# Edge sort of a four-layer graph network: 80 of the 400 record scatters put between the first two aggregation passes

### What does this kernel compute?

```python
edge_index = stack([src, dst])
h = relu(layernorm(x)); x = x + L0(h)   # agg = segment_sum(h[src], dst); two matmuls, batch norms
h = relu(layernorm(x)); x = x + L1(h)   # a_in  = segment_sum((h@W_in)[src]*w, dst)
                                        # a_out = segment_sum((h@W_out)[dst]*w2, src); gates
h = relu(layernorm(x)); x = x + L2(h)   # agg = segment_sum(h[dst]*w, src); two matmuls, batch norms
h = relu(layernorm(x)); x = x + L3(h)   # edge MLP on [h[dst], h[src]-h[dst]], mean over dst
```

### What does the change do?

The scatters are cut into halves of ten with three staging buffers in place of two. Eight halves go out before the placing loop, 24 in it (three for every 50 columns), and the last 80 scatters (`LATE`) are issued by GpSimd after the gathers of pass 0, from a copy of their records. The load of the parts moves behind the table store of layer 1; VectorE merges them between the iterations of pass 1, in pieces of 110 chunks, and ScalarE clears the second sum array in pass 1. In the sort, the sum over the 25 blocks is made by 25 matmuls with the identity (`rank`) in place of one VectorE reduction, and the running sum reads its ones from PSUM.

```diff
-            scatter_stage(0)
-            with pool.Fori(1, NORM_AT + 1) as i:
-                scatter_stage(i)
-
+            for h in range(PRE_H):
+                scatter_half(h, h % STB)
+            with pool.Fori(0, PIT) as i:
+                for m in range(STB):
+                    h = PRE_H + m
+                    scatter_half((i, h // STB + 1, h), h % STB)
             pool.wait_ge(order_ready, 2)
             clear(0)
-            with pool.Fori(NORM_AT + 1, SIT) as i:
-                scatter_stage(i)
             table_ready(0)
             gathers(0, table, rowsbuf)
 
-            pool.wait_ge(rec_loaded, 16 * SPLIT)
-            for k in range(SPLIT - 1):
-                nc.gpsimd.tensor_tensor(recs[1][:, :, :], recs[1][:, :, :], part[k], ALU.add).then_inc(merged, 1)
-                pool.wait_ge(merged, k + 1)
-            clear(1)
+            pool.wait_ge(late_saved, 1)
+            pool.sem_inc(stages_begun, 1)
+            for k in range(LATE):
+                col = HALVES * SC + k
+                pool.wait_ge(sc_done[col % SPLIT], 16 * (col // SPLIT))
+                pool.sem_inc(stages_begun, 1)
+                scatter(col, late_slot[:, k:k + 1], late_rec[:, k, :])
...
-            with act.Fori(NORM_AT, SIT) as i:
+            with act.Fori(0, PIT) as i:
                 for k in range(COLS):
-                    if k in (0, COLS // 2):
-                        stage_half(i, 1 if k else 0)
-                    weigh((i - NORM_AT) * COLS + k, k // RING, k % RING)
+                    if k in STAGE_AT:
+                        m = STAGE_AT.index(k)
+                        stage_half(i, (PRE_H + m) % STB, PRE_H + m)
+                    weigh(i * COLS + k, k // RING, k % RING)
...
-            stage_rest(1)
+            stage_rest(1, 1, GITS // 2)
+            act.wait_ge(merged, SPLIT - 1)
+            nc.scalar.copy(agg_flat[1], TTm[:, 2 * N:2 * N + 1].to_broadcast([P, NB * S])).then_inc(sums_zero, 1)
+            stage_rest(1, GITS // 2)
...
-                link(V.tensor_tensor_scan(run.rearrange(flat), ones[0:EP, 0:1].to_broadcast([EP, NB * EC]),
+                link(V.tensor_tensor_scan(run.rearrange(flat), ps[2][0:EP, 0:1].to_broadcast([EP, NB * EC]),
                                           mask.rearrange(flat), 0.0, ALU.mult, ALU.add))
...
-                link(V.tensor_reduce(pos, run.rearrange("p b c -> p c b"), AX.X, ALU.add))
-
-                link(V.tensor_copy(ti, pos))
+                src = wait_filled(dve, f"rank{o}", 0)
+                V.tensor_copy(ti, src[0:EP, 0:EC]).then_inc(emptied[bank(f"rank{o}", 0)], 1)
...
-            sum_range(1, 0, FOLD_AT)
+            def merge(k):
+
+                dve.wait_ge(rec_loaded, 16 * SPLIT)
+                if k:
+                    dve.wait_ge(merged, k)
+                for c in range(0, CHUNKS, MERGE):
+                    cs = slice(c, c + MERGE)
+                    last = V.tensor_tensor(recs[1][:, cs, :], recs[1][:, cs, :], part[k][:, cs, :], ALU.add)
+                last.then_inc(merged, 1)
+
+            sum_range(1, 0, FOLD_AT - SPLIT + 1)
+            sum_between(1, [lambda k=k: merge(k) for k in range(SPLIT - 1)], FOLD_AT - SPLIT + 1)
...
+            def rank(o, turn):
+
+                dst = take_bank(f"rank{o}", 0)
+                for b in range(NB):
+                    pe.wait_ge(ranked, turn * NB + b + 1)
+                    last = mm(dst[0:EP, 0:EC], ident[0:EP, 0:EP], run[:, b, :], start=(b == 0), stop=(b == NB - 1))
+                done(last, f"rank{o}", 0)
```

More of the change, by code:

```diff
@@ L28 @@
 ITERS = (GROUPS + NB - 1) // SP_IT
+MERGE = 110
 HALF_U = (GROUPS + NB - 1) // 2
@@ L43 @@
 SC = 10
-SIT = EC // (2 * SC)
-NORM_AT = 4
 SPLIT = 5
+STB = 3
+PRE_H = 8
 RING = 5
-PIT = SIT - NORM_AT
+PIT = 8
 ROUNDS = EC // (PIT * RING)
 COLS = ROUNDS * RING
+STAGE_AT = (0, 17, 34)
+HALVES = PRE_H + STB * PIT
+LATE = EC - HALVES * SC
 FIELDS = 7
 PARTS = FIELDS - 2
-assert PIT * COLS == EC
+assert PIT * COLS == EC and SC % SPLIT == 0 and LATE % SPLIT == 0
 MID = N // 2
@@ L152, in gnn_kernel @@
         weight_col = acc[:, wcol0:wcol0 + NB]
+        late_slot = acc[0:EP, wcol0 + NB:wcol0 + NB + LATE].bitcast(i32)
+        late_rec = acc[0:EP, wcol0 + NB + LATE:wcol0 + NB + 5 * LATE].rearrange("p (c r) -> p c r", r=4)
         rows0 = 2 * 3 * NP - 2 * RING_G * S
@@ L162, in gnn_kernel @@
         free_tab = [t[:, PAIRS:PAIRS + GROUPS] for t in row_b]
-        assert wcol0 + NB <= tab0 and tab0 + 2 * PAIRS <= rows0
+        assert wcol0 + NB + 5 * LATE <= tab0 and tab0 + 2 * PAIRS + STB * SC * 4 <= rows0 and tab0 + 2 * PAIRS <= rows0
         assert NB * S + (SPLIT - 1) * 4 * CHUNKS <= tab0
@@ L200, in gnn_kernel @@
         node_tab = sb("node_tab", [1, PAIRS], i32)
+        sst_idx = sb("sst_idx", [EP, STB * SC], i32)
         sel_col = sb("sel_col", [P, 2, 4], f32)
@@ L227, in gnn_kernel @@
         blkf = Hm[0:EP, 6 * EC:6 * EC + EC // 2].bitcast(f16)
-        pos = Hm[0:EP, 7 * EC:8 * EC]
         slot = TTm[0:EP, 0:EC]
@@ L261, in gnn_kernel @@
         assert srt0 + 7 * NB + 2 <= g0
-        sst_idx = oh[0:EP, 0:1, 0:2 * SC].bitcast(i32).rearrange("p a c -> p (a c)")
-        sst_rec = oh[0:EP, 1:3, :].rearrange("p a c -> p (a c)")[:, 0:2 * SC * 4].rearrange(
-            "p (c r) -> p c r", r=4)
+        sst0 = tab0 + 2 * PAIRS
+        sst_rec = acc[0:EP, sst0:sst0 + STB * SC * 4].rearrange("p (c r) -> p c r", r=4)
         part = [acc[:, NB * S + k * 4 * CHUNKS:NB * S + (k + 1) * 4 * CHUNKS].rearrange("p (c r) -> p c r", r=4)
@@ L358, in gnn_kernel @@
         order_ready = sem("order_ready")
-        sc_staged = sems("sc_staged", 2)
+        sc_staged = sems("sc_staged", STB)
+        late_saved = sem("late_saved")
+        ranked = sem("ranked")
         sc_done = sems("sc_done", SPLIT)
@@ L384, in gnn_kernel @@
         sums_clear = sem("sums_clear")
+        sums_zero = sem("sums_zero")
         last_clear = sem("last_clear")
@@ L429, in gnn_kernel @@
             plan(f"table{o}", 2, [PARTS])
+            plan(f"rank{o}", 1, [3 + o])
         plan("turn_i0", 1, (6,))
@@ L499, in gnn_kernel @@
         PASSES = [(0, None, 0), (0, 1, 0), (1, 2, 1), (1, 1, 0), (0, None, 0)]
-        ORDER = ["count1", "table1", "count0", "table0", "turn_i0", "pick_i0", "T0", "z0", "up0", "down0", "back0", "T1", "turn1", "fold1",
+        ORDER = ["count1", "table1", "rank1", "count0", "table0", "rank0", "turn_i0", "pick_i0", "T0", "z0", "up0", "down0", "back0", "T1", "turn1", "fold1",
                  "locs1", "turn_i1", "pick_i1", "weights1", "in1", "weights2", "out1", "gates1", "back1", "T2", "z2", "up2", "down2", "back2", "T3", "q3", "p3", "down3", "back3"]
@@ L560, in _ @@
             store_table(0)
[L562 to L565, removed]
             relay(0)
@@ L574, in _ @@
             store_table(1)
+            for k in range(SPLIT):
+                sp.wait_ge(sc_done[k], 16 * (EC // SPLIT))
+                sp.dma_start(recs[1][:, :, :] if k == 0 else part[k - 1],
+                             recs_dram[k].rearrange("(p c) r -> p c r", p=P)).then_inc(rec_loaded, 16)
             relay(1)
@@ L659, in _, with scatter, scatter_half @@
             nc.gpsimd.tensor_copy(identb[:, :], ident[:, :]).then_inc(consts, 1)
[L661 to L675, removed]
+            def scatter(col, index, rec):
+                k = col % SPLIT
+                pool.indirect_dma_start(
+                    out=recs_dram[k], out_offset=bass.IndirectOffsetOnAxis(ap=index, axis=0), in_=rec,
+                    in_offset=None).then_inc(sc_done[k], 16)
+            def scatter_half(h, q):
+                pool.wait_ge(sc_staged[q], (h - q) // STB + 1 if isinstance(h, int) else h[0] + h[1])
+                pool.sem_inc(stages_begun, 1)
+                for k in range(SC):
+                    per = SC // SPLIT
+                    if not isinstance(h, int):
+                        pool.wait_ge(sc_done[k % SPLIT], h[0] * (16 * per * STB) + 16 * (h[2] * per + k // SPLIT))
+                        pool.sem_inc(stages_begun, 1)
+                    elif h * SC + k >= SPLIT:
+                        pool.wait_ge(sc_done[k % SPLIT], 16 * (h * per + k // SPLIT))
+                        pool.sem_inc(stages_begun, 1)
+                    s = q * SC + k
+                    scatter(k, sst_idx[:, s:s + 1], sst_rec[:, s, :])
             def gather_pair(i, j, src, dst):
@@ L760, in _, with stage_half @@
         def _(act):
-            def stage_half(i, q):
-                uses = 2 * SC // SPLIT
-                if not isinstance(i, int) or i > 0:
+            def stage_half(h, q, first):
+                per = SC // SPLIT
+                if not isinstance(h, int):
                     for k in range(SPLIT):
-                        act.wait_ge(sc_done[k], i * (16 * uses) + (0 if q else -8 * uses))
-                c0 = i * (2 * SC) + q * SC
+                        act.wait_ge(sc_done[k], h * (16 * per * STB) + 16 * per * (first - STB + 1))
```

(54 more changed lines are left out.)

### What did one profiled run look like?

How to read it: one execution, slowest core, us unless ns; L and a number is a source line. 1 busy time by engine, 2 the same in 40 slices (tenths; PEclk the granted TensorE clock), 3 DMA queues, 4 the chain that set the end, 5 groups by cost and what they waited for, 6 DMA issues and landing times.

```text
span 3840.7 us, 58269 instructions
## 1 busy us (share of the span) xinstructions
PE 2849.3 (74%) x12446; PEld 1948.5 (51%) x12447; DVE 2218.7 (58%) x6362; ACT 1190.0 (31%) x3212; POOL 2474.7 (64%) x2435
## 2 busy tenths in 40 slices
PE   0058888766667757666689977766666799999999
PEld 0024444444444434444467754344444348999996
DVE  8758888644433455444544444644444557888884
ACT  0067777300001430000000001400000537777773
POOL 1887777777776067777777774177777017666662
PEclk9999999877778878777789988877777899999999
DMA  3010000333332033333333332233333027777774
GB/s 100 1 36 2 2 2 2 94 104 105 104 105 71 22 111 105 105 105 104 107 103 102 102 104 59 70 104 105 104 105 102 5 104 216 212 215 212 213 213 134
DMA packets 168061, 381.67 MB, mean 99 GB/s; under 512 B 53423, under 2 KB 77974, under 8 KB 168011
## 3 DMA queue, kind: packets, MB, share of 16 engines
q0 software_dynamic: 123264, 322.26, 29.7%
q1 hardware_dynamic: 44747, 58.81, 4.7%
HBM read 352.65 MB, written 27.82 MB: 99 GB/s over the span
## 4 chain that ended last, share of the span: by engine, by line
PE 43%; issue 19%; POOL 15%; DMA 11%; DVE 8%; DVEq 1%; ACT 1%; ACTq 0%; POOLq 0%; SPq 0%
PE psum L1767 16%; PE psum L2032 9%; POOL acc L682 8%; POOL recs L672 7%; DMA acc<-table,stg_idx 6%; PE psum L2020 5%; DMA recs<-oh 5%; PE psum L1788 4%; PE psum L1942 4%; PE psum L1989 1%; DVEq L478 1%; DVE acc L1236 1%; DVE oh L1225 1%; DVE bst L1298 1%; PE psum L1973 1%
## 5 line engine op out<-in xcount | busy, mean ns | idle before, releaser
L682 POOL DMA_INDIRECT acc<-table,stg_idx x1568 | 1488.1, 949 | 507.0 <-issue 441.9
L1767 PE MATMUL psum<-acc,oh 128*128 x3520 | 1223.1, 499 | 579.6 <-SPq L548 234.0
L1767 PEld LDWEIGHTS psum<-acc,oh 128*128 128x128 f32 x3520 | 815.3, 247 | 968.6 <-issue 837.5
L1236 DVE TENSOR_TENSOR acc<-acc,psum 128x257 f32 (+1 forms) x880 | 371.1, 422 | 875.0 <-PE psum L1767 867.4
L829 ACT CAST stg_idx<-rec 128x2 int32 (+1 forms) x784 | 149.0, 193 | 1773.4 <-PE psum L1767 1749.9
L672 POOL DMA_INDIRECT recs<-oh x400 | 519.2, 1298 | 194.3 <-issue 191.5
L749 POOL DMA_INDIRECT TT<-qtable,stg_row x440 | 416.6, 947 | 189.6 <-issue 168.4
L1837 PE MATMUL psum<-H 125*128 125x440 bf16 x2000 | 410.7, 369 | 140.1 <-ACT H L781 139.9
L1227 DVE TENSOR_SCALAR oh<-iota,stg_lw 128x128 f32<-128x128 f32 x1320 | 403.8, 363 | 136.6 <-issue 136.5
L2032 PEld LDWEIGHTS psum<-oh,TT 128*128 128x128 f32 x3520 | 426.5, 191 | 20.2 <-issue 0.9
L2032 PE MATMUL psum<-oh,TT 128*128 128x128 f32 x3520 | 428.1, 275 | 0.6 <-ACT TT L1008 0.5
(11 more groups left out here) (224 smaller groups left out, 2482.4 us busy)
## 6 DMA issues: line engine op xcount, KB each, us to landing
acc<-table,stg_idx POOLq DMA_INDIRECT x1568
table<-H SPq DMA_DIRECT2D x12, 640.0 KB
TT<-loc_dram SPq DMA_DIRECT2D x22, 320.0 KB, 5.1
TT<-qtable,stg_row POOLq DMA_INDIRECT x440
Wm<-loc_dram SPq DMA_DIRECT2D x22, 320.0 KB, 4.8
recs<-oh POOLq DMA_INDIRECT x400, 2.6
qtable<-H SPq DMA_DIRECT2D x24, 256.0 KB, 2.0
recs<-H SPq DMA_DIRECT2D x5, 880.0 KB, 11.8
```

Of the source, the lines that this page charges most:

```text
L682: pool.indirect_dma_start(out=dst[:, c, 0:D], out_offset=None, in_=src, in_offset=bass.IndirectOffsetOnAxis(ap=stg_idx[:, c:c + 1], axis=0 ...
L1236: V.tensor_tensor(at, at, sum_bank(j)[:, 0:w], ALU.add).then_inc(added, 1)
L1767: last = mm(sum_bank(j)[:, 0:w], oh[:, 2 * j + k, :], rows_flat[:, ds(start[j] + k * S, w)], start=(k == 0), stop=(k == 1))
```

### How fast was the old version?

| | us |
|---|---|
| median of 3 runs | 3838.19 (3836.47 to 3840.56) |
| the profiled execution, its own time | 3842.47 |
| its span in the profile | 3840.7 |
| first and last start of a scatter | 78.3, 723.3 |
| busy: PE / DVE / ACT / POOL | 2849.3 / 2218.7 / 1190.0 / 2474.7 |
| mean granted TensorE clock, share of full | 0.867 |

### What did the forecast say?

GpSimd's scatters were taken to bound up to the first gather, with TensorE the placing loop's next bound. 102 us won before the gather, less some 4 us of costs, made net 98 us: 3740 us, range 3712 to 3768.

### Did it help?

Run time went down by 3.2%.

The changed kernel takes 3715.57 us (3711.29 to 3719.41, 4 runs) against 3838.15 us, a ratio of 0.968 (95% interval 0.9663 to 0.9697): 122.6 us faster. The prediction was 3740 us, range 3712 to 3768. The profiled execution took 3714.93 us, with a span of 3712.0 us and a granted clock of 0.857.

A forecast was written before the change was run, and what follows sets the result against it.

The forecast's parts named there:

- the scatters set the end: Before the first gather: GpSimd's scatters bound the placing loop, 20 per 25 columns at 1.51 us each, 484 us in all.
- only part of the 121 us can be won in the loop: Placing loop: 80 scatters of 1.51 us leave it, 121 us, not all won because the placing is the next bound.
- this bound is TensorE at 1.03 us a column: Placing loop: five products a column keep TensorE busy 1.03 us; estimated 1.05 us a column, 420 us for the loop.
- the loop begins at 187 us: Start of placing loop: 187 against 222.4 us, from 60 scatters needed, not 70, and a 16.9 us reduction less per sort.
- the late scatters fit into GpSimd's idle time between the passes: Between passes 0 and 1: 121 us of scatters fit 113.0 us idle plus near 19 us freed, costing nothing.
- pass 1 pays some 4 us: Pass 1: merges on VectorE, the clear on ScalarE and the record loads cost some 4 us together.
- strongest way to the other side: Late scatters overrun the gap, sums run cold in the sorts, merges stall gathers: all given back, 3850 us; slower 0.02.

### Why was the prediction right, and where it was off?

The kernel takes 3715.6 us against 3838.2, 122.6 us less; 98 were predicted. The main cause is that 80 of the 400 scatters no longer stand ahead of the first gather, on a GpSimd queue that set the end there. With the 80 put back ahead of it, and nothing else changed, the first gather came 108.7 us later (718.2 against 609.5 us) and the kernel took 108.3 us more. (These two, and all kernels with a part changed that are named below, also check the values of some register loads, which costs 71 us by itself; they are compared with the changed kernel in that form, 3786.9 us, with a placing loop of 412.6 us.) The placing loop, in which VectorE, ScalarE and TensorE place the records of the other order while GpSimd scatters, begins 44.7 us sooner and is 83.3 us shorter.

- That the scatters set the end, 30.2 us for every 25 columns: right. ScalarE's wait for them, 71.6 us in 410, is gone, and the placing loop went from 487.0 to 403.7 us.
- That only part of the 121 us can be won in the loop, as the placing comes up as the next bound: right. That this bound is TensorE at 1.03 us a column, put at 1.05 and 420 us for the loop: the step that failed. It is VectorE, at 403.7 / 400 = 1.01 us. The prediction gave VectorE no price at all, though it was busy 405.8 us for the same 400 columns in the kernel before. With one of its four rows a column left out the loop fell from 412.6 to 371.2 us; with one of TensorE's five products left out it stayed (410.9). TensorE's own pace, seen when it alone bound, is 0.93 us. The 1.03 was too large for two reasons. TensorE's granted clock was 0.92 in those rows, a mean of its levels of 2.4 and 1.2 GHz, while it waited 54.9 us of 410, nearly all for ScalarE, and a product lasted 369 ns; in the changed kernel it waited 13.5 us of 350, the clock was 1.00 (2.4 GHz) and a product lasted 349 ns, which makes 0.97 us of the 1.03. The other 0.04 is waiting that the busy time held. The loop was put 16 us too long. The Trainium skill, page "Perfetto Trace Analysis", section "Identifying the Most-Contended Engine", warns that the matmul busy share is no good measure of how near TensorE is to its limit, and says of the other engines that their occupancy is. The traces agree: TensorE was busy 387.8 and VectorE 385.0 of 403.7 us, and only VectorE's share told which of them bound.
- That the loop begins at 187 us: it began at 177.7. The matmuls in place of the reduction of 16.9 us end in a wait of 7.4 us in the first sort and 8.4 in the second, put at 6. Only the first counts: it moves the first scatter from 78.3 to 69.2 us. The second sort is 8.4 us shorter too, but nothing waited for it: VectorE makes the first rows of the loop at 146.9 us, and ScalarE begins at 177.7, when the scatters it waits for have landed. The third buffer saves the landing of ten scatters, an estimated 15 us. The scatter that had been held 20.7 us by VectorE's running sum, of which the prediction only said that it may shrink, takes 1.2 us now. The prediction didn't write out its 35 us; the sum that comes nearest, 15 and twice 10.9, counts a sort that isn't on the way and leaves out the held scatter that is, so that it came within 10 us of the 44.7 is in part luck. With the three undone together the loop began 40.1 us later and the kernel took 29.6 us more.
- That the late scatters fit into GpSimd's idle time between the passes and cost nothing: right. They end 11.35 us before GpSimd may go on, and the stretch from the end of pass 0 to the start of pass 1 was 149.5 us with them and 150.6 in a kernel that leaves them out.
- That pass 1 pays some 4 us for the merges on VectorE and the clear on ScalarE: from its first weighted rows to its last copy it went from 492.2 to 495.4 us, 3.2 more. Nothing of the strongest way to the other side (late scatters that overrun, cold sums, stalled gathers, 3850 us) came: the granted clock while TensorE made the sums was 1.00 in the first sort and 0.92 in the second.

What the start brings by itself, without the 80 scatters moved, is open. With all three of its parts in place but the 80 scatters ahead of the gather, that gather is 6.6 us earlier than in the kernel before, but in that kernel GpSimd also waits some 21 us in the loop for ScalarE's staging. With the scatters moved, undoing the three parts costs 29.6 us.

### What carries over to other kernels?

Where a queue of many equal steps sets the end of a stage, look for a later stretch in which its engine waits for others, count both in us, and move as many steps there as fit; what is off the way must be needed late. Then ask which engine is next, price every engine of the stretch and not only two of them, and for TensorE don't divide its busy time by the count: a pipelined product that waits is counted as busy, and its granted clock may be lower than it will be (0.92 against 1.00 here). An engine that never waits in the row of its idle time is the better witness, and taking one operation a turn from each suspect settles it. Of a part that gets faster ask who waits for it: here one of two equal sorts counted and the other did not.

### What did the runs show of the hardware?

One operand's place decides whether VectorE holds up GpSimd. The running sum takes 20.99 us in both kernels. In the kernel before, both its inputs are in SBUF, and the scatter issued during it lasted 20.65 us. VectorE's and GpSimd's timelines of the kernel before (start, us, what):

```profile
100.80 20.99 DVE L1080 TENSOR_TENSOR_SCAN acc<-ones,acc 125x10000 f32<-125x10000 f32 x1
...
102.14 20.65 POOL L672 DMA_INDIRECT recs<-oh  x1 [0.30 <-issue]
123.09 1.19 POOL L672 DMA_INDIRECT recs<-oh  x1 [0.30 <-issue]
...
126.07 15.05 POOL L672 DMA_INDIRECT recs<-oh  x1 [0.30 <-issue]
```

and of the kernel after, where its ones come from PSUM:

```profile
91.64 20.99 DVE L1100 TENSOR_TENSOR_SCAN acc<-psum,acc 125x10000 f32<-125x10000 f32 x1
...
92.25 1.18 POOL L673 DMA_INDIRECT recs<-acc,sst_idx  x1 [0.30 <-issue]
...
117.59 14.45 POOL L673 DMA_INDIRECT recs<-acc,sst_idx  x1 [0.30 <-issue]
```

With the ones back in SBUF (together with the reduction and the later first staging) it was 20.82 us again. The Trainium skill, page "SBUF — State Buffer", section "SBUF: two separate sides", says that a VectorE operation with two SBUF inputs contends for one port pair with a GpSimd operation that reads SBUF, and that whichever starts first holds the pair for its whole instruction. The trace agrees for the running sum. A second case goes further: the scatter of 14.45 us lies under 25 VectorE operations of 0.6 us one behind the other, each with two SBUF inputs, and got through at the end of the row of them, not between two. The merges in pass 1, four such operations at a time and 2.19 us long, stretched a gather from 0.95 to 1.17 us at most in the group I looked at.

It goes the other way too, and in the loop with every scatter. Scatters and selector rows of the kernel after, from GpSimd's and VectorE's timelines:

```profile
146.30 1.19 POOL L673 DMA_INDIRECT recs<-acc,sst_idx  x1 [0.30 <-issue]
147.79 1.19 POOL L673 DMA_INDIRECT recs<-acc,sst_idx  x1 [0.30 <-issue]
...
146.91 0.57 DVE L1339 TENSOR_SCALAR H<-H 125x128 bf16<-125x128 f16 x1
...
147.96 0.24 DVE L1339 TENSOR_SCALAR H<-H 125x128 bf16<-125x128 f16 x1
```

The same operation takes 0.57 us when it begins 0.61 us after a scatter's start, and 0.24 us when it begins 0.17 us after one. From 190 to 580 us, of the 406 VectorE operations that begin 0.55 to 0.85 us after a scatter's start 380 take more than 0.38 us, and of the other 1214 only 13. So the scatters in the loop are part of VectorE's price: for the same 1658 operations it was busy 406 us in the kernel before, with 320 instructions of GpSimd in the loop, and 385.0 in the changed kernel with 258. That is an estimated 0.3 us for each scatter, though not all of it need be theirs, as the changed kernel with checked loads has 259 and 394.0 us.

GpSimd's clear of 5.5 us now stands right behind the loop and holds VectorE as well. VectorE's timeline of the kernel after and, under it, of the changed kernel with checked loads, where the last weighed row is followed by the first gather 18.1 us later and not 13.6:

```profile
584.97 3.33 DVE L1171 TENSOR_SCALAR H<-iota,sel_col 110x128 f32<-110x128 f32 x1
585.14 3.21 DVE L1172 TENSOR_SCALAR H<-iota,sel_col 110x68 f32<-110x68 f32 x1
588.26 0.27 DVE L1171 TENSOR_SCALAR H<-iota,sel_col 110x128 f32<-110x128 f32 x1
```

```profile
591.14 6.58 DVE L1346 TENSOR_SCALAR H<-H 125x128 bf16<-125x128 f16 x1
```

The same operation takes 0.27 us undisturbed; here it ended when the clear did, at 588.2 us. With checked loads it was the last row of the last column that was held, 6.58 us in place of 0.31, with the last products and the first gather waiting behind it. Of that, 5.0 us reached the first gather: it came 13.1 us behind the last weighed row in three other kernels with checked loads, whose last row was not held. In the changed kernel it is an estimated 3 us (3.33 - 0.27) that are still on the path. Why the loop was 403.7 us in the changed kernel and 411 to 413 us in it with checked loads and in four kernels made from that one, with VectorE busy in 95% of it each time and no instruction of it changed, stays open. What grew is the time of VectorE's operations, 385.0 to 394.0 us for 1658 of them.
